# Self-attention of a decoder block as one unrolled pipeline over pairs of sequences, its causal mask added by a matmul

### Which function is being tuned?

```python
# x (32, 56, 256), ctx (32, 1500, 256), all float32
q = (x @ Wq.T).reshape(b, t, H, D).transpose(0, 2, 1, 3)     # H = 16 heads, D = 16
k = x @ Wk.T                                                 # one head, shared
v = (x @ Wv.T)[:, None]
q = apply_rope(q); k = apply_rope(k[:, None])
scores = jnp.einsum('bhqd,bokd->bhqk', q, k) * D ** (-0.5)
causal = jnp.tril(jnp.ones((t, t), dtype=bool))
scores = jnp.where(causal[None, None], scores, -jnp.inf)
probs = jax.nn.softmax(scores, axis=-1)
attn = jnp.einsum('bhqk,bokd->bhqd', probs, v)
attn = attn.transpose(0, 2, 1, 3).reshape(b, t, HID) @ Wo.T
x = _layernorm(x + attn)
x = _layernorm(x + cross_attention(x, ctx))
x = _layernorm(x + feed_forward(x))
```

### What does the change do?

The second block is gone; one block holds everything, without loops. Each engine runs an unrolled sequence of iterations, and iteration i works on the probabilities of pair i-3, the output projection of pair i-4, the scores of pair i, and the transposed rows of pair i-5. The projections of chunks 1 to 3 stand in iterations 0 to 2. The padded copies `qs` and `xs` are gone; TensorE reads `qT` and `xT` directly. The causal mask is put into PSUM by a product of a rounded identity and a rounded mask, two more matmuls of 448 columns in a pair, and the scores are added to it; the scale moves into the exponential. VectorE reads the scores from PSUM. The normalised rows are written straight into `X` with another form of instruction, and ScalarE's copy into `X` is gone. The input `xT` is loaded in four parts.

```diff
--- before.py
+++ after.py
@@ self_attention @@
-        qs = sb("qs", [P, 2, KD, 2, SLOT])
-        xs = sb("xs", [P, 2, KD, 2, SLOT])
+        ident = sb("ident_rounded1", [P, P], F32R)
+        causal = sb("causal_rounded", [P, T], F32R)
         kbd = sb("kbd", [P, 2, 2, HB, T])
-        sm = sb("sm", [P, H, T])
+        sm = sb("sm", [P, 2, H, T])
...
+        TB, VB, YB = 4, 6, 7
+        PROJ = (TB, TB + 1, YB)
+        PC = GR // NCH
...
-                sp.dma_start(xT[:], a["xT"].rearrange("(k p) n -> p k n", p=P)).then_inc(s_xt, 16)
+                for c in range(NCH):
+                    sp.dma_start(xT[:, :, c * CT:(c + 1) * CT],
+                                 a["xT"][:, c * CT:(c + 1) * CT].rearrange("(k p) n -> p k n", p=P)
+                                 ).then_inc(s_xt[c], 16)
...
+                def project(c):
+                    pe.wait_ge(s_xt[c], 16)
+                    for t in range(3):
+                        if c > 0:
+                            pe.wait_ge(s_cp, (c - 1) * 3 + t + 1)
+                        for k in range(KD):
+                            w = wqr[:, k, t * P:(t + 1) * P] if t < 2 else wk[:, k, :]
+                            last = nc.tensor.matmul(ps[:, PROJ[t], 0:CT], w, xT[:, k, c * CT:(c + 1) * CT],
+                                                    start=(k == 0), stop=(k == KD - 1))
+                        last.then_inc(s_prj, 1)
...
+                def own_values(g):
+                    if g >= 4:
+                        pe.wait_ge(s_at, g - 3)
+                    if g == 0:
+                        pe.wait_ge(s_wo, 32)
+                        pe.wait_ge(s_z, 3)
+                    else:
+                        pe.wait_ge(s_vs, g)
+                    for b in range(2):
+                        for k in range(KD):
+                            for hp in range(2):
+                                last = nc.tensor.matmul(
+                                    ps[SLOT * hp:SLOT * hp + T, VB, 2 * P + 2 * DH * b:2 * P + 2 * DH * (b + 1)],
+                                    xT[:, k, rows(g, b)], wv[:, k, hp, :], start=(k == 0), stop=(k == KD - 1),
+                                    skip_group_check=True)
+                    last.then_inc(s_v, 1)
+                def scores(g):
+                    if g >= 2:
+                        pe.wait_ge(s_sb, g - 1)
+                    if g == 0:
+                        pe.wait_ge(s_r, 2)
+                    for k in range(KD):
+                        nc.tensor.matmul(ps[:, 2 * (g % 2) + k, 0:HB * T], ident[:],
+                                         causal[:].unsqueeze(1).to_broadcast([P, HB, T]), start=True, stop=False,
+                                         skip_group_check=True)
+                    pe.wait_ge(s_kb, (g + 1) * 2)
+                    for k in range(KD):
+                        for b in range(2):
+                            last = nc.tensor.matmul(ps[SLOT * b:SLOT * b + T, 2 * (g % 2) + k, 0:HB * T],
+                                                    qT[:, k, rows(g, b)],
+                                                    kbd[:, g % 2, b, :, :].rearrange("p h n -> p (h n)"),
+                                                    start=False, stop=True, skip_group_check=True)
+                    last.then_inc(s_s1, 1)
...
+                def project_out(g):
+                    pe.wait_ge(s_at, g + 1)
+                    if g >= 1:
+                        pe.wait_ge(s_ya, g)
+                    if g >= 2:
+                        pe.wait_ge(s_x1t, (g - 1) * KD)
+                    for k in range(KD):
+                        last = nc.tensor.matmul(ps[:, YB, 0:D], at[:, k, :], wo[:, k, :], start=(k == 0),
+                                                stop=(k == KD - 1))
+                    last.then_inc(s_y, 1)
...
+                def turn_rows(g):
+                    pe.wait_ge(s_xn, g + 1)
+                    pe.wait_ge(s_ya, min(g + 2, GR))
+                    if g >= 1:
+                        pe.wait_ge(s_x1t, g * KD)
+                    for k in range(KD):
+                        last = nc.tensor.transpose(ps[:, YB, D + k * P:D + (k + 1) * P], X[:, g, k * P:(k + 1) * P],
+                                                   C("ident"))
+                    last.then_inc(s_xr, 1)
...
+                project(0)
+                for i in range(GR + 6):
+                    if 0 <= i - 3 < GR:
+                        turn_probs(i - 3)
+                    if 0 <= i - 4 < GR:
+                        project_out(i - 4)
+                    if i < GR:
+                        own_values(i)
+                        scores(i)
+                    if 1 <= i + 1 < NCH:
+                        project(i + 1)
+                    if 0 <= i - 3 < GR:
+                        attend(i - 3)
+                    if 0 <= i - 5 < GR:
+                        turn_rows(i - 5)
...
+                def maximum(g):
+                    dve.wait_ge(s_s1, g + 1)
+                    nc.vector.reduce_max(mx[:].rearrange("p (k h) -> p k h", k=KD),
+                                         ps[:, 2 * (g % 2):2 * (g % 2) + 2, 0:HB * T]
+                                         .rearrange("p k (h n) -> p k h n", n=T), AX.X).then_inc(s_mx, 1)
+                def shift(g):
+                    dve.wait_ge(s_mx, g + 1)
+                    if g >= 2:
+                        dve.wait_ge(s_ex, g - 1)
+                    nc.vector.tensor_tensor(sm[:, g % 2, :, :].rearrange("p (k h) n -> p k h n", k=KD),
+                                            ps[:, 2 * (g % 2):2 * (g % 2) + 2, 0:HB * T]
+                                            .rearrange("p k (h n) -> p k h n", n=T),
+                                            mx[:].rearrange("p (k h) -> p k h", k=KD).unsqueeze(3)
+                                            .to_broadcast([P, KD, HB, T]), ALU.subtract).then_inc(s_sb, 1)
...
+                def apply(g):
+                    dve.wait_ge(s_pw, g + 1)
+                    nc.vector.scalar_tensor_tensor(row(g), y[:], mv[:, 0:1], rs[:, 0:1].to_broadcast([P, D]),
+                                                   ALU.subtract, ALU.mult).then_inc(s_xn, 1)
...
+                for i in range(GR + 4):
+                    if 0 <= i - 4 < GR:
+                        moments(i - 4)
+                    if 0 <= i - 1 < GR:
+                        total(i - 1)
+                    if i < GR:
+                        maximum(i)
+                    if 0 <= i - 4 < GR:
+                        apply(i - 4)
+                    if i < GR:
+                        shift(i)
...
-                    for k in range(KD):
-                        for b in range(2):
-                            last = nc.tensor.matmul(ps[SLOT * b:SLOT * (b + 1), 2 * par + k, 0:HB * T],
-                                                    qs[:, par, k, b, :], kbd[:, par, b, :, :].rearrange("p h n -> p (h n)"),
-                                                    start=True, stop=True)
-                    last.then_inc(s_s1, 1)
-                    pe.wait_ge(s_wo, 32)
-                    pe.wait_ge(s_vs, g)
-                    for b in range(2):
-                        for hp in range(2):
-                            for k in range(KD):
-                                last = nc.tensor.matmul(
-                                    ps[SLOT * hp:SLOT * (hp + 1), 6, 256 + 32 * b:256 + 32 * (b + 1)],
-                                    xs[:, par, k, b, :], wv[:, k, hp, :], start=(k == 0), stop=(k == KD - 1),
-                                    skip_group_check=True)
-                    last.then_inc(s_v, 1)
-                def rest(i, par, first=False):
-                    g = i * 2 + par
-                    pe.wait_ge(s_pn, g + 1)
-                    for hp in range(NP):
-                        last = nc.tensor.transpose(ps[:, 4 + hp // 4, (hp % 4) * P:(hp % 4 + 1) * P],
-                                                   pn[:, par, 2 * hp:2 * hp + 2, :].rearrange("p h n -> p (h n)"),
-                                                   C("ident"))
-                        if hp % 4 == 3:
-                            last.then_inc(s_t1, 1)
-                    if not first:
-                        turn(g - 1)
-                    pe.wait_ge(s_vs, g + 1)
-                    pe.wait_ge(s_pt, (g + 1) * 2)
-                    for hp in range(NP):
-                        for b in range(2):
-                            q = 32 * (hp % 4)
-                            o = (hp // 4) * P + b * SLOT
-                            last = nc.tensor.matmul(ps[q:q + 32, 6, o:o + SLOT], vs[:, par, b, :],
-                                                    pts[:, hp, b * SLOT:(b + 1) * SLOT], start=True, stop=True,
-                                                    skip_group_check=True)
-                    last.then_inc(s_pv, 1)
-                    pe.wait_ge(s_at, g + 1)
-                    pe.wait_ge(s_x1t, g * KD)
```

(214 more changed lines are left out.)

133 lines of the change are left out of this document (8 added, 125 removed).

### Where does the old version spend its time?

The page is one execution under the profiler, slowest core; times in us unless marked ns, Lnnn a source line. Parts: engine busy times, 40 slices in busy tenths (PEclk is TensorE's granted clock), DMA queues, the critical chain, the costliest instruction groups (busy, mean ns, idle before and its releaser), DMA issues. The chain is left out here.

```text
span 1303.9 us, 53083 instructions
## 1 busy us (share of the span) xinstructions
PE 1184.1 (91%) x23132; PEld 853.8 (65%) x23132; DVE 830.6 (64%) x2119; ACT 542.0 (42%) x780; POOL 399.2 (31%) x840
## 2 busy tenths in 40 slices
PE   6666765999999999999999999999987999999997
PEld 3344443788787887887888877878866455555543
DVE  1577773788788877878888877887863231414233
ACT  2223320455555555555555555555544221212110
POOL 0545432332232322322322223223210333334342
PEclk9678875899999999999999999999989999999999
DMA  8400000344454443444444444444460000000000
GB/s 233 119 1 0 0 0 1 100 136 128 138 142 125 135 138 123 127 137 130 141 118 142 142 125 128 140 133 133 121 147 3 1 0 1 8 8 7 9 7 22
DMA packets 72136, 112.51 MB, mean 86 GB/s; under 512 B 8828, under 2 KB 62332, under 8 KB 71932
## 3 DMA queue, kind: packets, MB, share of 16 engines
q1 hardware_dynamic: 71932, 109.39, 28.2%
HBM read 107.55 MB, written 1.84 MB: 84 GB/s over the span
## 5 line engine op out<-in xcount | busy, mean ns | idle before, releaser
L813 DVE TENSOR_REDUCE mx<-ps 112x1 f32<-112x500 f32 (+1 forms) x768 | 487.1, 655 | 150.2 <-PE ps L695 143.9
L934 ACT ACTIVATE probsT<-ps 125x1008 f32<-125x1008 f32 (+1 forms) x384 | 376.3, 980 | 341.0 <-PE ps L738 341.0
L695 PE MATMUL ps<-ctxT,qbd 32*112 32x500 f32 x1536 | 456.9, 639 | 10.3 <-POOL ctx_ones L662 8.5
L725 PE MATMUL ps<-qbd,ctxT 32*125 32x112 f32 x6144 | 443.5, 281 | 1.1 <-issue 1.1
L725 PEld LDWEIGHTS ps<-qbd,ctxT 32*125 32x125 f32 x6144 | 372.2, 185 | 5.0 <-issue 4.1
L758 PE MATMUL ps<-probsT,ctx_ones 125*32 125x56 f32 x12288 | 234.4, 216 | 9.9 <-issue 9.9
L758 PEld LDWEIGHTS ps<-probsT,ctx_ones 125*32 125x32 f32 x12288 | 176.1, 110 | 99.8 <-issue 99.4
L738 PE MATMUL ps<-mT,sel_masked 32*125 32x504 f32 (+1 forms) x768 | 181.7, 465 | 0.0
L695 PEld LDWEIGHTS ps<-ctxT,qbd 32*112 32x112 f32 x1536 | 132.1, 173 | 51.8 <-DVE mx L813 10.0
L618 POOL TENSOR_TENSOR nm_split<-nm,unit 112x4 fp32r<-112x4 f32 x64 | 13.3, 208 | 480.1 <-DVE nm L824 480.1
L1373 DVE TENSOR_TENSOR gated<-silu,ps 128x448 f32<-128x448 f32 x48 | 29.7, 618 | 181.0 <-ACT silu L1279 181.0
(11 more groups left out here) (134 smaller groups left out, 1130.7 us busy)
## 6 DMA issues: line engine op xcount, KB each, us to landing
ctxT<-in_ctxT SPq DMA_DIRECT2D x64, 750.0 KB, 7.2
ctxN<-in_ctx SPq DMA_DIRECT2D x32, 1500.0 KB
xT<-in_xT SPq DMA_DIRECT2D x1, 1792.0 KB, 9.5
X<-in_x SPq DMA_DIRECT2D x2, 896.0 KB
out<-out_rows SPq DMA_DIRECT2D x32, 56.0 KB
w<-in_w13T SPq DMA_DIRECT2D x1, 1536.0 KB, 8.0
b<-in_b13T SPq DMA_DIRECT2D x8, 96.0 KB, 7.9
w<-in_w2T SPq DMA_DIRECT2D x1, 768.0 KB, 9.6
```

The lines of the kernel that those rows point to most:

```text
L695: nc.tensor.matmul(ps[0:PR, bank, 0:UN], qbd[rows, npar, k, :, :].rearrange("p h n -> p (h n)"), cT[rows, npar, k, u * UN:(u + 1) * UN], s ...
L725: nc.tensor.matmul(ps[0:KT, 2 * (h % 2) + j, o + t * PR:o + (t + 1) * PR], cT[rows, par, k, at:at + KT], qbd[rows, par, k, :, :].rearrange ...
L813: nc.vector.reduce_max(mx[:, p, u:u + 1], ps[0:PR, bank, 0:free], AX.X).then_inc(s_mx, 1)
L934: nc.scalar.activation(pT[:, h % 6, :, 0:cols], ps[0:KT, bank:bank + 2, 0:cols], ACT.Exp).then_inc(s_ex, 1)
```

### How fast was the old version?

| | before |
|---|---|
| median of 3 runs | 1303.89 us |
| the profiled execution, its own time | 1305.72 us |
| its span | 1303.9 us |
| mean granted clock of TensorE | 0.949 |
| PE busy | 1184.1 us (91%) |
| DVE busy | 830.6 us (64%) |
| ACT busy | 542.0 us (42%) |
| POOL busy | 399.2 us (31%) |

### What happened to the run time?

Run time went down by 5.8%.

The changed kernel takes 1226.09 us (1225.7 to 1227.04), against 1302.97 us (the median of four runs, the three of the table above among them); the ratio is 0.9415, 95% interval 0.9401 to 0.9429. That is 77 us less.

A forecast was written before the change was run, and what follows sets the result against it. With six pairs in flight the busiest engine was to bound: start 22 + 16 pairs 110 + drain 14 = 146 us, against 206 us, 60 us less. Forecast 1244 us, range 1230 to 1266 us.

The forecast's parts named there:

- the mechanism: In self-attention's pairs: the engine-to-engine chain bounds at 10.4 us a pair; with six pairs in flight the busiest engine bounds.
- the length of a pair: In self-attention: 6.9 us a pair with bubbles and a clock near full, 110 us for 16 pairs.
- the start: Before the first pair: scores can begin near 22 us instead of 38.9 us.
- the drain: Behind the pairs: finishing the last pairs adds some 14 us.
- The clock: TensorE in the pairs: a clock near but not at full, against a mean of 0.78 before.
- TensorE's own work: TensorE in a pair: 5.5 us at full clock, plus about 0.4 us for the two mask matmuls.
- VectorE's gaps: VectorE in a pair: 5.1 us of work becomes some 6.0 us with gaps between dependent instructions.
- VectorE's last step: Last step of the normalisation on VectorE: from 1.68 us to about 0.4 us in its new form, an estimate.
- The mask: VectorE in a pair: two masking passes of 0.61 us go; two mask matmuls add about 0.4 us on TensorE.
- the later projections: Projections after the first chunk: they fall into iterations that have no attending to do yet.
- The rival to slower: TensorE at half clock through the pairs: some 12 us a pair, kernel about 1334 us; chance of slower 0.04.

### Why was the prediction wrong?

**The direction and the mechanism held.** The prediction said that a pair took 10.4 us (9.5 us from scores to scores, without what lies behind the last ones) because only one pair's scores ran ahead, and that the busiest engine would bound once six pairs are in flight. The changed kernel takes 1226.09 us against 1302.97 us. The order is the main cause: with every engine going through the pairs in the old order, and all the rest of the change kept but the place of the projections, the kernel took 1282.55 us against 1225.15 us. That is 57 us of the 80 us that it gained on that chip, where the kernel before took 1305.04 us; of the rest, in the old order, the mask on TensorE has 10 us, and the start and what else was changed 13 us. With the mask on VectorE in both, the order was worth 50 us (1292.47 against 1242.46 us).

**The step that failed was the length of a pair, 6.9 us "with bubbles, and a clock near but not at full".** Measured are 5.5 us a pair. From the first scores to the end of the last pair's share the 16 pairs with three chunks of projections took 95.5 us (19.0 to 114.5 us), where the prediction had 110 us. That is 15 of the 18 us by which the forecast was too high; the start (19.0 us, forecast 22 us) has 3 us, and the drain is right within 2 us. Four things went into the 6.9 us or stood beside it:

- The clock. It was taken below full, from the 0.78 of before. That low clock went with TensorE's idle time, 33% of the pairs before (112.2 of 167.1 us busy), and the change takes that idle time away: the granted clock is 1.00 with TensorE busy all of 65.65 us. In the old order it is 0.84, with 73 of 100 us busy, though single pairs there ran at 1.00. The Trainium skill, on the page "TensorE: Matmul & The Clock Gate", "What's actually happening", says that the default state is throttled, and that activity releases the throttle. These traces agree, with 1.00 where TensorE is busy throughout. The clock also moved the length of a pair little: in the kernel before a pair at 1.00 took 9.6 us, against 9.8 us on average (58.57 to 195.18 us), and in the changed kernel with the mask on VectorE it took 7.2 us at 0.78 as at 0.98.
- TensorE's own work. It was put at 5.5 us a pair at full clock and 0.4 us for the mask, 5.9 us. Measured are 5.5 us with the mask (65.65 us in 12 pairs) and 5.1 us without it (35.4 us in 7).
- VectorE's gaps. 5.1 us of work were given 0.9 us of gaps. The gaps are not there: 62.9 of 65.65 us are busy. VectorE's work is interleaved from different pairs, so a dependent instruction mostly finds its operand ready. The 5.1 us of work came out near (5.2 us) partly by chance: the last step stayed longer than forecast, and the subtraction, reading the scores from PSUM, took 1.08 us in place of 1.32 us, which the prediction had not counted.
- VectorE's last step. Its new form was expected to bring it from 1.68 us (a mean that holds one step of 0.41 us; beside GpSimd it was 1.77 us) to 0.4 us. It takes 1.19 us in the pairs and 0.48 us in the drain, where GpSimd is idle, and it ends just behind GpSimd's multiplication. The form itself gained nothing: started 0.07 us behind that multiplication, the old form took 1.77 us and the new one, in the old order, 1.90 us; with GpSimd idle they took 0.41 and 0.48 us. The 1.19 us come with the new order, in which it starts 0.78 us behind. This miss went against the kernel, and it was hidden by the others. The Trainium skill has the rule on the page "SBUF — State Buffer", "Who interferes with whom": a VectorE instruction with two inputs in SBUF contends with a GpSimd instruction that reads SBUF, and whoever is second blocks. The new form still reads two tiles from SBUF, and the trace agrees: 1.19 us and 1.90 us in two orders, against 0.48 us.

**What sets 5.5 us.** The prediction left open which of the two engines it would be. Without the two mask matmuls a pair still took 5.53 us and the kernel 1224.52 us, with TensorE busy 35.4 of 38.7 us: it is VectorE. With more work on VectorE and less on TensorE, the mask moved back, a pair took 7.2 us.

**The mask.** The prediction counted 1.2 us a pair less on VectorE. Put back on VectorE with pairs in flight, mask and scale cost 16 us (1242.46 us), 1.1 us for the passes and 0.7 us for a subtraction that meets GpSimd in SBUF; in the old order they cost 10 us (1292.47 against 1282.55 us), as there they partly filled a wait.

**The start.** The prediction took the whole distance from 38.9 us to 22 us as gain, and the later projections as nearly free. Scores do begin at 19.0 us, but with all projections ahead of the pairs they begin at 31.45 us and the kernel is no slower (1225.15 us). An early start is paid back by iterations of 7.5 to 9.3 us with projections in them, against 2.6 to 5.1 us without. What the start gained is the time between 29.5 or 31.5 us, when the projections can be done, and 38.9 us: 7 to 9 us. Most of it comes from no longer waiting for the end of a block that SyncE, issuing context loads until 35.4 us, held up; the last 3 us before 38.9 us were GpSimd's copies and keys for the first pair. It is read from the traces; the run meant to bring the wait back, by holding TensorE until the input rows had landed, held nothing (scores at 29.83 us, 1291.76 us), so this share was not tested alone. With the old order and the mask on VectorE the kernel took 12.6 us less than the kernel before (1292.47 against 1305.04 us), and the 9.4 us of start are inside that; the loops, the other staging copies and ScalarE's copy have the remaining 3 us, which were not separated and are less than the spread of the runs (1298.83 to 1307.2 us for the kernel before).

**The rival to slower,** TensorE at half clock throughout, did not come, since the pipeline keeps TensorE busy. Its sum also took 44 us for start and drain, where the forecast had 36 us. Of the 57 us of the order the waits have most: in the old order a pair took 8.8 us with TensorE at a clock of 1.00, against 5.5 us in the new one, and 9.2 us on average. The clock's share is thus some 0.4 us a pair, about 6 us. VectorE's waits (2.0 us for the exponential, 0.7 us for the inverse deviation) and its longer last step (0.7 us) are 3.4 us a pair by the trace.

### What carries over to other kernels?

When no engine is full and a pair's chain bounds, put more pairs in flight in the program order of every engine, and forecast the new period as the busy time of the fullest engine, nearly without gaps, with TensorE's work at full clock if it will be busy throughout. Where another engine is full, a lower TensorE clock need not lengthen the period at all (7.17 and 7.16 us here). Before counting on a cheaper form of a VectorE instruction, look at what GpSimd does beside it and how many operands are in SBUF. Work that an engine has to do anyway, as the projections here, gains nothing by being moved behind an earlier start. A block's end waits for the slowest issuer of loads, even of loads that nobody in the next block reads.

### What did the runs show of the hardware?

- The same VectorE instruction on 128 x 256 elements (y from SBUF, the deviation from SBUF) took 0.48 us with GpSimd idle, 1.19 us when GpSimd's multiplication had begun 0.8 us ahead of it, and 1.90 us when it had begun 0.07 us ahead. Another form of the same step took 0.41 us and, 0.07 us behind, 1.77 us. A subtraction on 128 x 896 elements took 1.08 us with an operand in PSUM, and 1.82 us with both in SBUF beside GpSimd's key products. The first ended 0.28 us behind GpSimd's multiplication in both cases, the second 0.95 us behind the key products; that GpSimd had been holding a port is not measured here by itself.
- SyncE took 20 us (14.6 to 34.8 us before) to issue two loads of the context while earlier ones were running, so an engine that only issues transfers can be the last to reach the end of a block.
